# Loading and splitting the expert weights of a decoder layer during the attention instead of after it

**Trace summary.** One profiled execution on the slowest core, in us unless ns is written; L12 is line 12 of the kernel. 1 busy time (PEld: TensorE's weight loads), 2 busy tenths in 40 slices (PEclk: granted clock), 3 DMA queues, 4 the chain that ended last, 5 costly groups with the idle time before them and its releaser, 6 DMA issues.

```text
span 487.4 us, 13729 instructions
## 1 busy us (share of the span) xinstructions
PE 431.6 (89%) x4508; PEld 298.3 (61%) x4508; DVE 355.5 (73%) x1236; ACT 296.4 (61%) x951; POOL 200.5 (41%) x247
## 2 busy tenths in 40 slices
PE   4759899998998998998998988678799999999993
PEld 3314455665655565655655546556688888888782
DVE  5474567787878878778778776788477777777594
ACT  1124677877877887877868785663155555555530
POOL 7701103012225244252312324566066666666481
PEclk9967999999999999999999998958899999999997
DMA  7700100001102102002011101712133333332294
GB/s 193 185 24 1 48 2 31 31 14 50 31 9 79 31 9 91 19 25 75 25 48 44 38 19 40 229 56 78 51 96 90 91 98 89 92 94 70 85 334 132
DMA packets 41605, 34.69 MB, mean 71 GB/s; under 512 B 6465, under 2 KB 36433, under 8 KB 41537
## 3 DMA queue, kind: packets, MB, share of 16 engines
q1 hardware_dynamic: 36478, 24.51, 17.5%
q0 software_dynamic: 4320, 8.99, 5.5%
q10 hardware_dynamic: 738, 0.33, 0.2%
HBM read 17.26 MB, written 12.09 MB: 60 GB/s over the span
## 4 chain that ended last, share of the span: by engine, by line
PE 63%; DVE 21%; ACT 7%; issue 6%; SPq 1%; DMA 1%; DVEq 0%; ACTq 0%
PE ps_scores L855 10%; PE ps_shared L872 6%; ACT probs L949 5%; PE ps_shared L723 5%; PE ps_scores L809 5%; PE ps_scores L677 5%; PE ps_scores L706 5%; DVE negmax L1157 4%; PE ps_shared L660 3%; PE ps_shared L863 3%; PE ps_shared L823 3%; PE ps_scores L702 2%; PE ps_scores L711 2%; DVE res L1211 2%; PE ps_scores L847 2%
## 5 line engine op out<-in xcount | busy, mean ns | idle before, releaser
L610 POOL DMA_INDIRECT ys<-ctx_t,xload x71 | 69.1, 974 | 47.4 <-ACT ctx_t L1044 44.8
L949 ACT ACTIVATE probs<-ps_scores 128x512 f32<-128x512 f32 x128 | 73.5, 613 | 10.9 <-PE ps_scores L711 10.9
L591 POOL DMA_INDIRECT xs<-xrow,posu x64 | 64.0, 999 | 27.3 <-DVE rsum L1279 13.6
L597 POOL TENSOR_TENSOR x1b<-x,bias 128x128 f32<-128x128 f32 x32 | 14.5, 454 | 140.7 <-DVE x L1178 140.6
L855 PE MATMUL ps_scores<-wide,xe 128*128 x213 | 68.2, 430 | 0.0
L1157 DVE TENSOR_REDUCE negmax<-ps_scores 128x4 f32<-128x512 f32 x64 | 42.8, 676 | 17.4 <-PE ps_scores L684 17.4
L945 ACT ACTIVATE s_copy<-ps_scores 128x512 f32<-128x512 f32 x64 | 37.6, 599 | 27.4 <-PE ps_scores L684 27.4
L1362 DVE COPY probs<-ps_shared 128x256 f32<-128x256 f32 x71 | 30.1, 424 | 23.6 <-PE ps_shared L863 23.6
L872 PE MATMUL ps_shared<-wd,probs 128*128 x284 | 43.4, 276 | 0.1
L677 PE MATMUL ps_scores<-wide,qk 32*128 32x512 f32 x256 | 37.9, 662 | 6.2 <-ACT probs L949 4.4
L1157 DVE TENSOR_REDUCE negmax<-s_copy 128x4 f32<-128x512 f32 x64 | 42.8, 676 | 0.0
(11 more groups left out here) (219 smaller groups left out, 1040.3 us busy)
## 6 DMA issues: line engine op xcount, KB each, us to landing
xload<-xs SPq DMA_DIRECT2D x71, 66.0 KB, 1.8
wide<-qk SPq DMA_DIRECT2D x64, 64.0 KB, 1.9
wide<-ys SPq DMA_DIRECT2D x8, 512.0 KB, 8.4
ctx_t<-in_ctx SPq DMA_DIRECT2D x32, 64.0 KB, 1.9
out_x<-res SPq DMA_DIRECT2D x8, 256.0 KB, 3.1
ys<-ctx_t,xload POOLq DMA_INDIRECT x71, 2.3
wd<-in_L_ffn_w_down SPq DMA_DIRECT2D x8, 128.0 KB, 3.4
xs<-xrow,posu POOLq DMA_INDIRECT x64, 2.3
```

Of the source, the lines that this page charges most:

```text
L591: pool.indirect_dma_start(out=xs, out_offset=bass.IndirectOffsetOnAxis(ap=posu[:, g % 2, k, u:u + 1], axis=0), in_=xrow[:, g % 2, k, u, :] ...
L610: pool.indirect_dma_start(out=ys, out_offset=bass.IndirectOffsetOnAxis(ap=xload_i[:, i % XL, C + 1:C + 2], axis=0), in_=ybuf[:, i % 4, :], ...
L949: act.activation(probs[:, b % 2, j * HJ:(j + 1) * HJ, :].rearrange("p a t -> p (a t)"), SC[score_bank(("scores_t", b), j)][:], ACT.Exp)\
```

**Timings so far.**

| what | value |
|---|---|
| time, median of 3 runs | 489.04 us (488.62 to 491.23) |
| profiled execution, its own time | 489.47 us |
| its span in the profile | 487.4 us |
| PE busy | 431.6 us (89%) |
| DVE busy | 355.5 us (73%) |
| ACT busy | 296.4 us (61%) |
| POOL busy | 200.5 us (41%) |
| chain that ended last | PE 63%, DVE 21%, ACT 7%, issue 6% |
| mean granted TensorE clock | 0.956 |

**Reference program.**

```python
x = x + attn(layernorm(x))                 # 16 heads of 8, causal
x = x + xattn(ctx, ctx, layernorm(x))      # one head of 128
h = layernorm(x)                           # 4096 tokens x 128

logits = h @ router_w.T                    # 8 experts
rw, sel = top_k(softmax(logits), 2)
g = einsum('td,edf->etf', h, w_gate)       # w_gate, w_up: 8 x 128 x 256
u = einsum('td,edf->etf', h, w_up)
y = einsum('etf,efd->etd', silu(g) * u, w_down)
moe = einsum('te,etd->td', cw, y)          # cw: rw at sel, 0 elsewhere
shared = silu(h @ sw_gate) * (h @ sw_up) @ sw_down
out = x + moe + sigmoid(h @ gate_w.T) * shared
```

**Modification.**

`wide` grows from 32 to 48 KB per partition: the heads of odd groups in the first third, the heads of even groups in the second, and a third that no heads use. The raw weights are loaded into that last third by SyncE in its slots -12 to -9, behind its `turn_max` stage, that is, behind the row of maxima of batches 13 to 16. ACT writes `wgu_hi` over the heads of the even groups, in its slots 33 to 36 instead of 39 to 42, once the transposed scores of batch 27, the last of an even group, are made. DVE subtracts in place, in its slots 30 to 33 instead of 36 to 39. Numbers and sizes of the copies, subtractions and loads stay.

```diff
         ("turn_max", 25, None, None),
+        ("weights", 12, None, None),
         ("project", 27, 0, 0),
...
         ("split", -27, None, None),
-        ("weights", -39, None, None),
+        ("weights", -33, None, None),
         ("xproject", -8, None, None),
...
         ("xscores", -5, None, None),
-        ("weights", -36, None, None),
+        ("weights", -30, None, None),
         ("route", -11, None, 0),
...
-        wide = sb("wide", [128, 2 * E * 2 * FF], fp32r)
-        k_heads = wide[:, 0:2 * HJ * GB * T].bitcast(fp32).rearrange("p (g i t) -> p g i t", g=2, i=HJ)
-        q_heads = wide[:, 2 * HJ * GB * T:].bitcast(fp32).rearrange("p (g i t) -> p g i t", g=2, i=HJ)
-        wgu_hi = wide[:, 0:E * 2 * FF].rearrange("p (e f) -> p e f", e=E)
-        wgu_lo = wide[:, E * 2 * FF:].rearrange("p (e f) -> p e f", e=E)
+        HEADS = HJ * GB * T
+        wide = sb("wide", [128, 6 * HEADS], fp32r)
+        heads_all = wide[:, 0:4 * HEADS].bitcast(fp32).rearrange("p (z n i t) -> p z n i t", z=2, n=2, i=HJ)
+        k_heads = [heads_all[:, 1 - z, 0] for z in range(2)]
+        q_heads = [heads_all[:, 1 - z, 1] for z in range(2)]
+        wgu_hi = wide[:, 2 * HEADS:4 * HEADS].rearrange("p (e f) -> p e f", e=E)
+        wgu_lo = wide[:, 4 * HEADS:6 * HEADS].rearrange("p (e f) -> p e f", e=E)
+        wgu_raw = wgu_lo.bitcast(fp32)
...
-        wgu_raw = [m[:, 0:4 * 2 * FF].rearrange("p (e f) -> p e f", e=4) for m in (vst[:].rearrange("p u h v -> p (u h v)"), flat)]
...
-            w.run("SP", dict(turn_x2=turn_x2, project=project, turn_max=turn_max))
-
-            w.bank_read(("values", B - 1))
-            for e in range(E):
-                for k, m in enumerate((w_gate[e], w_up[e])):
-                    sp.dma_start(wgu_raw[e // 4][:, e % 4, k * FF:(k + 1) * FF], m).then_inc(wgu_in[e // 4], 16)
+            def weights(n):
+                for e in (2 * n, 2 * n + 1):
+                    for k, m in enumerate((w_gate[e], w_up[e])):
+                        sp.dma_start(wgu_raw[:, e, k * FF:(k + 1) * FF], m).then_inc(wgu_in[e // 4], 16)
+
+            w.run("SP", dict(turn_x2=turn_x2, project=project, turn_max=turn_max, weights=weights))
...
             def weights(n):
                 for e in (2 * n, 2 * n + 1):
                     act.wait_ge(wgu_in[e // 4], 16 * 2 * 4)
-                    act.wait_ge(scored_t, NJ * B)
-                    act.activation(wgu_hi[:, e, :], wgu_raw[e // 4][:, e % 4, :], ACT.Copy).then_inc(wgu_hi_done, 1)
+                    act.wait_ge(scored_t, NJ * (B - GB))
+                    act.activation(wgu_hi[:, e, :], wgu_raw[:, e, :], ACT.Copy).then_inc(wgu_hi_done, 1)
...
             def weights(n):
                 for e in (2 * n, 2 * n + 1):
                     dve.wait_ge(wgu_hi_done, e + 1)
-                    dve.tensor_tensor(wgu_lo[:, e, :], wgu_raw[e // 4][:, e % 4, :], wgu_hi[:, e, :].bitcast(fp32), ALU.subtract)\
+                    dve.tensor_tensor(wgu_lo[:, e, :], wgu_raw[:, e, :], wgu_hi[:, e, :].bitcast(fp32), ALU.subtract)\
                         .then_inc(wgu_split, 1)
```

More of the change, by code:

```diff
@@ L466, in project @@
                 for i in range(HJ):
-                    sp.dma_start(heads[i:128:HJ, g % 2, i, :], qk[i:128:HJ, g % 2, 1 - n, :]).then_inc(placed[g % 2], 16)
+                    sp.dma_start(heads[g % 2][i:128:HJ, i, :], qk[i:128:HJ, g % 2, 1 - n, :]).then_inc(placed[g % 2], 16)
             def turn_max(b):
@@ L676, in scores @@
                     r = slice(32 * j, 32 * (j + 1))
-                    pe.matmul(bank[j][:], qk[r, g % 2, 0, ts], k_heads[r, g % 2, :, ts], start=True, stop=True)
+                    pe.matmul(bank[j][:], qk[r, g % 2, 0, ts], k_heads[g % 2][r, :, ts], start=True, stop=True)
                 if b == 0:
@@ L705, in scores_t @@
                     r = slice(32 * j, 32 * (j + 1))
-                    pe.matmul(bank[j][:], qk[r, g % 2, 1, ts], q_heads[r, g % 2, :, ts], start=False, stop=True)
+                    pe.matmul(bank[j][:], qk[r, g % 2, 1, ts], q_heads[g % 2][r, :, ts], start=False, stop=True)
                 for j in range(NJ):
@@ L1096, in _ @@
                             .broadcast_to([HD // 2, 2 * NJ, HD // 2, HJ])).then_inc(arranged, 1)
-            clear(k_heads[:, 0])
+            clear(k_heads[0])
             dve.wait_ge(set_filled[1], 1)
@@ L1142, in turn_x @@
                 if g == 0:
-                    clear(q_heads[:, 0])
-                    clear(k_heads[:, 1])
-                    clear(q_heads[:, 1])
+                    clear(q_heads[0])
+                    clear(k_heads[1])
+                    clear(q_heads[1])
                     late_setup()
```

**Outcome.** Run time went up by 0.88%.

The kernel with the change took 493.41 us (median of 10 runs, 492.44 to 495.20), the kernel before beside it 489.06 us (10 runs, 488.62 to 491.23): a ratio of 1.0088, 95% interval 1.007 to 1.0107, so 4.35 us slower. The profiled execution took 494.93 us, 1.5 us more than the median, its span is 493.0 us, and its mean granted TensorE clock is 0.949.

The account below looks back on a forecast made before the run. The prediction took a five-engine pipeline running out of batches, with TensorE bounded by short DVE and ACT steps. Terms -0.7 + 1.3 + 1.2 + 0.3 = +2.1 us, taken as +1.8 us: 490.8 us, range 488.2 to 493.0.

Parts of the forecast that it names:

- DVE's second pair on the chain: Behind the step at 288.30 us, in DVE work that is itself the chain from 287 to 294 us: +1.3 us.
- ACT's fourth pair ahead of the bias step: Four ACT copies move into the attention; the last two stand ahead of the bias step at 302.31 us, on the chain: +1.2 us.
- ACT's third pair beside DVE's second or in idle time: In the attention, the third pairs were said to run beside the other added pairs or in idle time, adding nothing.
- First pairs: Before 284 us, where TensorE is near full, the first pairs of ACT and DVE were allowed +0.3 us.
- The loads in the middle of the attention: 2 MB of loads move to where the DMA engines are mostly idle: given nothing, early or late.
- The end: Splits removed at 314 to 326 us; one subtraction pair, 1.22 us, leaves the chain before the last normalization: -0.7 us.
- The argument for the other side: Added pairs slide into waits and the emptier end brings full clock sooner: about 487.8 us; chance of faster 0.1.
- The discount "some will be absorbed": Over the whole sum: some added time is absorbed in overlapping waits, so +2.1 us is taken as +1.8 us.

**Why the prediction was wrong in size and right in direction.**

The forecast was a small loss, 490.8 us with a range up to 493.0 us; the measured time was 493.41 us against 489.06 us. ACT copies and DVE subtracts the weights of two experts in one slot; such two instructions are called a pair here, and each engine has four. The main cause of the 4.35 us is that DVE's second pair and ACT's fourth pair stand ahead of steps that the end of the attention waits for, and to a smaller part ACT's third. With DVE's second pair moved one slot on and the fourth pair of both engines moved back to the end of the attention the kernel ran at 0.999 (0.9966 to 1.0014) of the time before. With all copies of ACT left in the attention, but behind the bias and copy of the cross-attention's projection, and DVE's second pair moved, it ran at 1.0002 (0.9981 to 1.0023).

- **DVE's second pair on the chain, forecast +1.3 us: right.** The trace after has it there with 1.20 us: the routing behind it, which does not read its result, starts later by the whole pair. The Trainium skill, "TensorE: Matmul & The Clock Gate", section "Architectural detail", says that ACT and DVE are strict FIFO. The traces agree: what stood behind the pair waited for it, 1.20 us on DVE and 1.13 us on ACT.
- **ACT's fourth pair ahead of the bias step, forecast +1.2 us: right.** It is on the chain with 1.13 us, and the products behind it start 1.04 us later.
- **ACT's third pair beside DVE's second or in idle time, forecast 0: too little.** With the change, the step from batch 29 to batch 30 is 0.35 us longer than DVE's pair explains. With DVE's second pair moved away the step is still 0.35 or 0.36 us longer than before, and 0.01 us once ACT's pairs stand behind the bias step. With DVE's subtractions all left at the end and only ACT's copies moved, this pair was on the chain (1.13 us at 294.22 us), but that step grew by 0.36 us only, as TensorE had other products to do for most of the pair's time.
- **First pairs, forecast +0.3 us for work in slots where TensorE is near full: too much.** From 263 to 288 us the lag behind the kernel before grows by 0.06 us.
- **The loads in the middle of the attention, forecast 0: right.** With loads and layout changed and the splits left in their old slots the ratio was 0.999 (0.9962 to 1.0017).
- **The end, forecast -0.7 us: right in the trace.** The forecast was that the last normalization would no longer wait for a pair of subtractions. From the second last router product to the last the lag falls from 4.79 to 4.01 us, by 0.78 us, and no subtraction stands on the chain there. Not all of it is kept: the shared expert starts sooner into the same stretch at half clock. With DVE's second and the fourth pair moved, the last router product gained 0.79 us on the ones before it, and the first product of the shared expert's second group had lost 0.32 us of that again.
- **The step that failed: the clock was counted only as a possible gain.** The argument for the other side was that a shorter end might bring TensorE back to full clock sooner. A longer time at half clock had no term in the sum, and no reason was given for leaving it out. The opposite of a gain happened in the traced execution. TensorE was idle for about 2.4 us of the 5 us from 290 us on in both kernels; behind that the granted clock was 0.5 for 6.8 us instead of 3.4 us, and in a second stretch from about 316 us on for 17.1 us instead of 13.7 us. Eight products of the last batch's transposed scores took 1.71 us instead of 0.86 us, and the first twelve of the shared expert 4.90 us instead of 4.49 us. By the lag behind the kernel before, 1.17 us are lost up to the last exponentials and 0.4 us at the shared expert, 1.6 us that no term of the sum held. With ACT's third pair the sum by measured terms is 1.2 + 0.35 + 1.05 + 1.17 + 0.4 - 0.8 = 3.4 us, of 4.1 us that this trace loses between batch 29 and the last tile of the experts. The 95% interval of the measured loss is 3.4 to 5.2 us, so up to 1 us of the 4.35 us stays without a term.
- **The discount "some will be absorbed", -0.3 us: wrong.** Both pairs came through at about full length, 1.20 us on the chain for DVE's and a lag of 1.04 us for ACT's.

What stays open is how much of the extra time each pair calls forth through the clock. Two kernels that run the same program up to 302 us had 6.8 and 3.4 us at half clock before it, which alone made 1.24 us between them, so one trace does not tell: a part of the 1.6 us above can be chance. That ACT's pair costs more than its length is measured: with DVE's second pair moved, putting ACT's pairs behind the step of the chain saved 3.5 us (494.20 to 490.67 us), for steps of 1.04 us and, of the third pair, 0.35 us; moving the fourth pair of both engines away saved 3.8 us (to 490.42 us), for its step of 1.04 us. The median of the mean clocks rose from 0.9455 to 0.955 and 0.956. For DVE's pair alone, 2.1 us by the medians (492.55 against 490.42 us) for its 1.20 us, the excess is not clear of the noise; in its trace the two stretches were as long as with the whole change, 6.8 and 17.1 us, while the median of the mean clocks was no lower (0.958). Those medians are rough, as some executions lack the records of the half clock ahead of about 41 us. That the clock carries what goes beyond the length of the pairs fits these numbers and was not isolated in a run for either.

**What to carry to other kernels.**

Work that nothing waits for yet could be moved into busy slots here at no measured cost when it stood behind the step that the other engines wait for, not ahead of it: the same eight copies in the same slots cost 0.6% or nothing by that order alone. Look for the run of one engine in the chain where the work will land, count its whole length, and ask what runs beside it and will be uncovered. Where the granted clock already falls to half in the kernel before, allow for a delay to cost more than its length, as ACT's fourth pair did here (3.8 us for 1.04 us).

**What the runs showed of the hardware.**

- The stretch at half clock that begins at 293 to 296.5 us, near the end of the attention, was 3.4 or 6.8 us long, both in executions of the same instructions. The stretch before the shared expert, from 313.5 to 316.5 us on, was 13.7 or 17.1 us long in the traces of the eight kernels: 17.1 us in all those with a ratio of 1.004 or more, and also with the splits in their old slots (0.999). The Trainium skill, "TensorE: Matmul & The Clock Gate", Part 1, names a state at full and one at half rate; the traces agree, every stretch was at one of the two.
- A granted clock of 1.00 in the first 40 us can be a gap in the clock records. Between 35 and 40 us the trace with DVE's pair 2 later has 1.00 and that of the kernel before 0.50, yet TensorE is busy for 3.59 us in both, and the same eight products take 2.09 us in both at 32.6 us and 1.14 us in both some 10 us later. In three of the eight traces the records begin only at about 41 us. By an estimate from the 13.7 and 17.1 us that the other traces have at half clock there, the mean clock of such an execution comes out 0.014 to 0.017 too high, though nothing ran faster. Busy times, then the products (start us, us), each time first with DVE's pair 2 later, then before:

```profile
35.00:40.00 5.00, 3.59 (x39) 1.39 (x30) 2.48 (x4) 1.36 (x3) 0.00 (x0) 1.00 0.00 0
35.00:40.00 5.00, 3.59 (x39) 1.39 (x30) 2.47 (x4) 1.35 (x3) 0.00 (x0) 0.50 0.00 0
...
32.56 2.09 PE L680 MATMUL ps_scores<-wide,qk 32*128 32x512 f32 x8
42.48 1.14 PE L680 MATMUL ps_scores<-wide,qk 32*128 32x512 f32 x8
...
32.57 2.09 PE L677 MATMUL ps_scores<-wide,qk 32*128 32x512 f32 x8
42.98 1.14 PE L677 MATMUL ps_scores<-wide,qk 32*128 32x512 f32 x8
```
